# Edge loop of a two-layer graph network: three of a tile's thirteen copies of turned counts made by VectorE, ten by ScalarE

## What was changed

VectorE copies batches 3, 8 and 10 of every tile, after its one-hots of groups 3, 6 and 7. The copies signal a semaphore of their own, and whoever waits for a batch waits on the semaphore of the engine that copied it. The wait for a free store buffer stands before every copy. ScalarE still issues all stores, after waiting for both copies.

```diff
+        dve_batches = {3: 3, 8: 6, 10: 7}
+        copied_by_dve = sorted(dve_batches)
+        copied_by_act = [n for n in range(NBATCH) if n not in dve_batches]
+        def wait_copied(eng, st, batch):
+            if batch in dve_batches:
+                eng.wait_ge(tp_used_v, len(copied_by_dve) * st + copied_by_dve.index(batch) + 1)
+            else:
+                eng.wait_ge(tp_used, len(copied_by_act) * st + copied_by_act.index(batch) + 1)
+        def wait_buffer(eng, st, store):
+            per_tile = len(range(store % 4, NSTORE, 4))
+            late(eng, rows_out[store % 4], 16 * (per_tile * st + store // 4))
...
             with dve.If(fast == 1):
+                def rows(st, par, batch):
+                    tiles = tiles_of(batch)
+                    store = batch // 2
+                    half = batch % 2 * 4 * P
+                    wait_buffer(dve, st, store)
+                    dve.wait_ge(tp_ready, st * NBATCH + batch + 1)
+                    dve.tensor_copy(rowsT[:, store % 4, half:half + len(tiles) * P],
+                                    tp[:, (par + batch) % 2, 0:len(tiles) * P]).then_inc(tp_used_v, 1)
...
                         if attend and gi == 5:
                             node_qkv(b - 3)
+                        if turns:
+                            for batch in copied_by_dve:
+                                if dve_batches[batch] == gi:
+                                    rows(b - 1, 1 - par, batch)
...
-                    if batch % 2 == 0:
-                        per_tile = len(range(buf, NSTORE, 4))
-                        late(act, rows_out[buf], 16 * (per_tile * st + store // 4))
-                    act.wait_ge(tp_ready, n + 1)
-                    act.activation(rowsT[:, buf, half:half + len(tiles) * P], tp[:, (par + batch) % 2, 0:len(tiles) * P],
-                                   ACT.Copy).then_inc(tp_used, 1)
+                    if batch not in dve_batches:
+                        wait_buffer(act, st, store)
+                        act.wait_ge(tp_ready, n + 1)
+                        act.activation(rowsT[:, buf, half:half + len(tiles) * P], tp[:, (par + batch) % 2, 0:len(tiles) * P],
+                                       ACT.Copy).then_inc(tp_used, 1)
                     if batch % 2 == 1 or batch == NBATCH - 1:
                         cols = slice(store * 8 * P, (4 * batch + len(tiles)) * P)
-                        act.wait_ge(tp_used, n + 1)
+                        wait_copied(act, st, 2 * store)
+                        if batch % 2 == 1:
+                            wait_copied(act, st, batch)
                         act.dma_start(count_rows[bass.ds(st * P, P), cols], rowsT[:, buf, 0:cols.stop - cols.start]
                                       ).then_inc(rows_out[buf], 16)
...
                 def turn(st, par, batch):
-                    n = st * NBATCH + batch
-                    late(pe, tp_used, n - 1)
+                    if batch >= 2:
+                        wait_copied(pe, st, batch - 2)
+                    elif not (isinstance(st, int) and st == 0):
+                        wait_copied(pe, st - 1, batch - 2 + NBATCH)
```

More of the change, by code:

```diff
@@ L487, in graph @@
         oh_ready, grp_ready, slab_part = sem("oh_ready"), sem("grp_ready"), sem("slab_part")
-        tp_ready, tp_used, rows_ready = sem("tp_ready"), sem("tp_used"), sem("rows_ready")
+        tp_ready, tp_used, tp_used_v, rows_ready = (sem(n) for n in ("tp_ready", "tp_used", "tp_used_v", "rows_ready"))
         rows_out = [sem(f"rows_out{i}") for i in range(4)]
```

## The program it belongs to

```python
h = jnp.maximum(_layernorm(x, axis=-1), 0.0)
m = h[src] + edge_attr
aggr = segment_sum(m, dst, 6250)
x = x + h + relu(aggr @ W1 + b1) @ W2 + b2          # eps = 0
h = jnp.maximum(_layernorm(x, axis=-1), 0.0)
q, k, v = h[src] @ qW, h[dst] @ kW, h[dst] @ vW     # 4 heads of 24
w = exp(clip(sum(q * k), -10, 10))                  # per edge and head
x = x + h + segment_sum(w / segment_sum(w, src)[src] * v, src, 6250)
```

## The kernel as it stood

| | before |
|---|---|
| time, median of 3 runs | 3078.36 us (3075.55 to 3082.26) |
| the profiled execution's own time | 3077.09 us |
| its span | 3075.1 us |
| PE, DVE, ACT, POOL busy in the span | 72%, 86%, 76%, 52% |
| stretch 500 to 880 us (edge loop): PE, DVE, ACT, POOL busy | 330.46, 273.88, 272.21, 43.20 us of 380 us |
| the same stretch: granted TensorE clock, busy share of the DMA engines | 1.00, 0.79 |
| stretch 1150 to 3075 us (attention): PE, DVE, ACT, POOL busy | 1311.18, 1844.25, 1596.63, 1429.78 us of 1925 us |

### Its profile

The page is one execution under the profiler, slowest core; times in us unless marked ns, Lnnn a source line. Parts: engine busy times, 40 slices in busy tenths (PEclk is TensorE's granted clock), DMA queues, the critical chain, the costliest instruction groups (busy, mean ns, idle before and its releaser), DMA issues. The chain is left out here.

```text
span 3075.1 us, 72581 instructions
## 1 busy us (share of the span) xinstructions
PE 2228.7 (72%) x23141; PEld 1057.2 (34%) x23141; DVE 2639.9 (86%) x3641; ACT 2328.4 (76%) x3592; POOL 1601.5 (52%) x941
## 2 busy tenths in 40 slices
PE   4388888888888866666666666666666666666666
PEld 3277777777777741111111111111111111111111
DVE  5776777777777749999999999999999999999998
ACT  0376777777777758888878887888888888888887
POOL 1411011111111117777777777777777777777776
PEclk9999999999999979999999999999999999999999
DMA  5587788777777843333333333333333332333332
GB/s 160 143 287 262 268 274 275 268 267 266 274 266 269 277 152 84 88 87 88 87 86 87 88 87 84 89 85 89 85 88 92 82 90 85 90 88 87 86 88 56
DMA packets 318176, 449.80 MB, mean 146 GB/s; under 512 B 118228, under 2 KB 279580, under 8 KB 317942
## 3 DMA queue, kind: packets, MB, share of 16 engines
q1 hardware_dynamic: 258239, 282.06, 32.3%
q10 hardware_dynamic: 58903, 163.27, 14.5%
q0 software_dynamic: 800, 1.64, 0.2%
HBM read 268.78 MB, written 178.07 MB: 145 GB/s over the span
## 5 line engine op out<-in xcount | busy, mean ns | idle before, releaser
L1273 POOL TENSOR_TENSOR wa<-wa,counts 128x968 f32<-128x968 f32 (+1 forms) x637 | 1425.7, 2238 | 498.9 <-ACT wa L1253 498.9
L1187 PE MATMUL sca<-qb,kb 32*128 32x484 f32 (+1 forms) x2548 | 696.5, 623 | 615.7 <-DVE wa L1321 598.6
L1290 DVE SCALAR_TENSOR_TENSOR wb<-scb,counts 128x968 f32<-128x968 f32 (+1 forms) x637 | 741.1, 1163 | 56.0 <-issue 5.8
L1321 DVE TENSOR_SCALAR wa<-sca 128x968 f32<-128x968 f32 (+1 forms) x637 | 734.4, 1153 | 0.0
L1249 ACT ACTIVATE scb<-scb 128x968 f32<-128x968 f32 (+1 forms) x637 | 611.1, 959 | 154.6 <-DVE scb L1316 154.6
L1187 PE MATMUL scb<-qb,kb 32*128 32x484 f32 (+1 forms) x2548 | 696.5, 623 | 0.0
L1253 ACT ACTIVATE wa<-wa 128x968 f32<-128x968 f32 (+1 forms) x637 | 642.0, 1008 | 26.3
L1200 PE MATMUL acc<-wb,vb 128*32 128x484 f32 (+1 forms) x2548 | 645.5, 585 | 2.5 <-POOL wa L1273 2.5
L1200 PE MATMUL acc<-wa,vb 128*32 128x484 f32 (+1 forms) x2548 | 645.5, 585 | 0.0
L1187 PEld LDWEIGHTS sca<-qb,kb 32*128 32x128 f32 x2548 | 193.1, 185 | 1162.7 <-DVE wa L1321 1129.7
L931 ACT ACTIVATE slab<-grp 128x392 f16<-128x392 f32 x784 | 379.9, 498 | 230.2 <-PE grp L1035 164.3
(11 more groups left out here) (158 smaller groups left out, 1925.8 us busy)
## 6 DMA issues: line engine op xcount, KB each, us to landing
count_d<-rowsT ACTq DMA_DIRECT2D x294, 512.0 KB, 3.6
counts<-count_d SPq DMA_DIRECT2D x588, 242.0 KB, 2.6
attr_w<-in_edge_attr SPq DMA_DIRECT2D x392, 240.0 KB, 3.9
counts<-count_d SPq DMA_DIRECT2D x49, 232.0 KB, 2.6
keys_d<-srct SPq DMA_DIRECT2D x1, 6875.0 KB
dst_w<-dstf_d SPq DMA_DIRECT2D x196, 5.0 KB, 4.2
count_d<-rowsT ACTq DMA_DIRECT2D x49, 64.0 KB, 3.3
q_d<-qt SPq DMA_DIRECT2D x49, 64.0 KB, 3.5
```

The lines of the kernel that those rows point to most:

```text
L1187: last = pe.matmul(bank, kb[32 * q:32 * q + 32, t * P:(t + 1) * P], qb[32 * q:32 * q + 32, par, 0:wd], start=True, stop=True)
L1273: pool.tensor_tensor(wa[:, r, :, 0:wd], wa[:, r, :, 0:wd], cnt[:, t % C, 0:wd].unsqueeze(1).to_broadcast([P, 2, wd]), ALU.mult).then_inc(w ...
L1290: dve.scalar_tensor_tensor(out=wb[:, ring(t), :, 0:wd], in0=scb[:, (par + t) % 2, :, 0:wd], scalar=REST_LO, in1=cnt[:, t % C, 0:wd].unsque ...
L1321: dve.tensor_scalar(wa[:, r, :, 0:wd], sca[:, :, 0:wd], CLIP, -CLIP, ALU.min, ALU.max).then_inc(clip_a, 1)
```

## Measured

Change in run time: -0.59%.

| | before | after |
|---|---|---|
| median (lowest to highest, runs) | 3079.55 us (3075.55 to 3082.26, 4) | 3059.76 us (3058.22 to 3063.66, 4) |
| span of the profiled execution | 3075.1 us | 3057.9 us |
| edge loop: first to last sums of a tile (48 tiles apart) | 166.2 to 1111.6, 945.4 us | 166.5 to 1090.2, 923.7 us |
| attention: first to last clipping of scores | 1134.5 to 3060.6, 1926.1 us | 1113.8 to 3042.6, 1928.8 us |

The ratio is 0.9941, with a 95% interval of 0.9926 to 0.9956: 0.6% less, about 20 us by the medians. The edge loop became 21.7 us shorter (0.45 us for each tile: 19.70 to 19.24 us), and the attention 2.7 us longer, each read from one profiled execution.

A forecast was written before the change was run, and what follows sets the result against it. TensorE, nearly always busy, bounds the edge loop, stretched by waits for ScalarE's copies. Per tile 0.05 + 0.3, about 0.35 us, times 49 tiles gives 17 us less: 3061 us, range 3046 to 3075 us.

The forecast's parts named there:

- VectorE can copy in time: Edge loop, half-group 12: VectorE copies batch 8 in about 0.7 us, done by 514.8, before the grouping ends at 515.25.
- The feared late copy: One-hots and layer norm delay VectorE's copies; 0.2 us lost per tile net gives 3088 us; slower by over 0.2%: chance 0.07.
- Batch 3: Edge loop, half-group 8: moving it brings batch 4's copy, waited for 0.25 us, forward at most 0.1 us; counted 0.05.
- batch 10: Edge loop: TensorE did not wait for this copy, so moving it gains nothing.
- A part is given back at the hidden layer: Store issue and hidden layer behind batch 8's copy on ScalarE may cut the 0.42 us gain to 0.3 us per tile.
- The removed wait: Edge loop, half-group 12: the turn is held 0.42 us by batch 8's copy on ScalarE; all of it can go.

## Looking back

### Why the forecast of 17 us held, and which of its terms were off

**The main cause.** The forecast was 3061 us, 17 us under before. The kernel went from 3079.55 to 3059.76 us because one wait of TensorE in the edge loop went away: once in each of 49 tiles it stood 0.42 us, by its row, for the copy of batch 8, which ScalarE reached late, in its order behind a store issue and a group copy. With batch 8's copy alone given to VectorE the edge loop fell from 945.4 to 927.4 us, which is 18.0 of the 21.7 us that the full change took off it. When the same copy was given to VectorE one group of one-hots later, TensorE waited 1.07 us for it and the edge loop grew to 975.6 us. So the gain is the time at which the copy ends, not ScalarE's lighter load.

**VectorE can copy in time, at 0.7 us.** The forecast had the copy done before TensorE needs the bank. It took 0.69 us, and ended ahead of the grouping after which TensorE needs the bank. The feared late copy did not occur: VectorE waited 0.2 us per tile for the turn, and TensorE for none of the three copies. This step was right.

**Batch 3 and batch 10 are worth little.** The forecast gave batch 3 at most 0.1 us per tile (counted 0.05) and batch 10 nothing. With these two alone moved the edge loop took 4.4 us off, 0.09 us per tile, and the wait at half-group 8 fell from 0.25 to 0.17 us, which accounts for nearly all of it. The reason held: ScalarE's copy of batch 4 stands behind a group copy that itself waits for TensorE (0.51 us after the change). The two were not tried one by one.

**A part is given back at the hidden layer.** The forecast took 0.42 us at half-group 12 down to 0.3, because the store issue and the hidden layer stand behind the copy on ScalarE. The mechanism was right and the size too small: in the trace the wait for the hidden layer rose by 0.22 us. ScalarE issues the store of batches 8 and 9 (0.34 us, and only after the copy ahead of it has ended) before the hidden layer's activation. Before the change the store's issue ended 0.12 us after TensorE's product (517.14 and 517.02); after it, 0.34 us after the product (508.15 and 507.81). The difference is the 0.22 us. With the store issued behind the activation the wait fell from 0.87 to 0.52 us and the kernel took 3043.47 us, 16 us less again; that is more than the 0.22 us came to, as it takes away the older 0.12 us too.

**The removed wait was larger than its row.** The forecast priced the wait for batch 8 at the 0.42 us of its row. That row counts from the end of the grouping ahead (514.90 + 0.35 = 515.25). Without the wait the turn starts before that end, 0.16 us ahead of it (506.47 against 506.63). From the start of the grouping to the start of the turn it is 0.77 us before and 0.19 us after, so 0.58 us went. Counted in the same way half-group 8 gave 0.09 us (0.61 to 0.52 us) and the hidden layer took back 0.22 (1.00 to 1.22 us), in all 0.45 us per tile, the 0.45 measured. By the rows of waits alone it is 0.42 + 0.08 - 0.22 = 0.28; the rest was booked as busy time of TensorE, which fell by 9.4 us, 0.2 us per tile. The rows of the weight loads show more of it, 1.63 against 0.99 us per tile of waiting for ScalarE's copies.

**The near hit is in part luck.** Two terms were off and erred opposite ways: the removed wait measured 0.58 us where 0.42 was counted, and the part given back 0.22 us where 0.12 was counted. Batch 3 and 10 added 0.04. So the edge loop gave 0.45 us per tile for 0.35 forecast, 21.7 us for 17.

**The other stage was taken as fixed, and it isn't.** The sum held no term for the attention, which the diff doesn't touch. In the profiled executions it took 1926.1 us before and 1928.8 after, a small difference that was not traced to a cause. But with batch 8 alone moved it took 1939.1 us, and 8 of the 18 us were all that was left in the whole time. The cause is where VectorE's attention loop lies in its instruction stream: twenty empty instructions ahead of that loop in the kernel before lengthened the attention by 13.8 us and the kernel to 3091.08 us; 37 of them ahead of it in the kernel with batch 8 alone, which put the loop where the full change has it, brought the attention from 1939.1 to 1925.3 us and the kernel to 3063.28. What happens in the engine at such a place stays open. That three copies, unlike one, leave the loop at a place with short pauses was luck: the forecast had not looked at it, and another 13 us in the attention would have taken back most of the gain.

### What to carry to other kernels

Moving work off an engine is worth what another engine waits for it, so price each piece by the wait that ends with it, and then look at what stands next in that engine's order: here a store issue of 0.34 us ahead of a small activation took back 0.22 us per tile, and putting it behind gave 16 us in all. Read what a wait of TensorE is worth from start to start of the matmuls around it (0.58 us here), and not from the row of the wait (0.42 us). When a kernel has runtime loops, compare variants stage by stage: twenty instructions more ahead of a loop moved the time here by 13 us, two thirds of the gain of the change under test.

### What the runs showed of the hardware

- How long VectorE stands idle at the turn of a long runtime loop depends on where the loop's code lies. With 20 empty instructions ahead of the loop it paused 4.1 to 4.8 us at each of four turns (18.1 us together), waiting for nothing in the profile, and started 3.1 us after ScalarE on the same scores. In the kernel before it stood 1.9 to 2.2 us at each turn; three of these four waits are put down to TensorE's scores, one to nothing. The Trainium skill, page "Runtime: NRT & Kernel Launch", section "Instruction fetch mechanics", says that a taken branch whose target lies outside the two pages of code held on the engine must fetch that page before execution goes on. The long pause at every turn, with nothing else to release it, agrees with that; no run here shows the fetch itself, and why one place costs over 4 us and another about 2 stays open.
- Where several events must have come, the row of a wait named TensorE's product as the releaser of the hidden layer's activation (0.54 us), while a DMA issue of ScalarE's own queue had ended 0.05 us before it began, and the product 0.39 us before. With that issue moved the wait shrank to 0.20 us.
- VectorE's copy of 128x512 float32 from PSUM to SBUF took 0.69 us, ScalarE's 0.59 to 0.62 us.
